# Lows of groups 2 and 3 and of batch 1 by TensorE and ScalarE, statistics first on VectorE, the third job's maxima at beats 5 to 12

## Chip, cores and metric

One Trainium2 chip, all 8 NeuronCores. Each core runs the same program on its own order of the four batches and writes a slice of 256 of the 2048 rows. The metric is device time in microseconds, that of the slowest core. Engines: TensorE (PE), VectorE (DVE), ScalarE (ACT), GpSimd (POOL), SyncE (SP, which issues most DMAs).

## The reference

Two layers of cross-attention and a mixture of experts over x (4 batches, 512 rows, 128 features) and a context of 154 rows of 96 features per batch:

```python
x = x + _L0_xattn_ref(_layernorm(x), ctx, ctx, Wq, bq, Wk, bk, Wv, bv, Wo, bo)   # 16 heads of 8
x = x + _L0_ffn_ref(_layernorm(x), wg, W, b)                                     # 8 experts, one each, limited places
x = x + _L1_xattn_ref(_layernorm(x), ctx, Wq, Wk, Wv, Wo, bo)                    # 8 heads of 64
x = x + _L1_ffn_ref(_layernorm(x), gate_w, bias_e, up_w, down_w, shared_up, shared_down)
```

The first attention is computed for all four batches on every core, because the places of the experts are counted over all rows; the rest is done for the core's own 256 rows. The change touches the first attention:

```python
q = (query @ Wq + bq).reshape(B, Nq, 16, 8)
k = (key @ Wk + bk).reshape(B, Nk, 16, 8)
attn = softmax(einsum('bqhd,bkhd->bhqk', q, k) * SCALE)
```

## The kernel before

Everything is written by hand, engine by engine, with semaphores between them; each engine runs its own instructions in the order written. `banks` is PSUM, eight banks of 512 columns (`ps[0]` to `ps[7]`).

**Parts of a query.** Queries and keys are kept in f16 as a high part and a low part: high = f16(q + bias), low = (q + bias) - high, both written as f16. The product of a group of 4 heads sums high x high, high x low and low x high in one contraction. A batch has 4 groups. Batch 0 is handled *directly*: the projection gives all parts at once in PSUM (`DIRECT_BANK`), ScalarE writes what is to be taken off (`direct_high`, L440, tile `qh`), and VectorE writes the difference straight into the stacked queries `qst` (tile `asked`, L1153). Batches 1 to 3 take the projection of `queries` (L667), ScalarE's high part (`query_high`, L453), VectorE's low part (`query_low`, L1122, tile `qp`), three DMA writes to DRAM and two reads back that stack the parts (`write_queries`, `stack_queries`; semaphores `q_st2` to `q_st7`, one for each job from the third on).

**Jobs and beats.** A job is half a batch (two groups of heads), so there are 8 jobs; a batch's rows are 4 tiles of 128. For each job `k` PE first makes 8 *maxima* (`maximum(k, m)`, two products of 308 columns each, L727), VectorE takes the maximum over the keys (L1162, 616 columns), PE transposes the 8 results (L775), ScalarE writes their negative (`negm`, L509), and a DMA puts it into `qst`, so that the later scores come out already lowered by the maximum. Then come 10 *scores* (L741), each exponentiated by ScalarE (L486), three *units* of products with the values (L754), and the normalisation. Two score banks and two pairs of maxima banks alternate: maximum `t` waits for VectorE to have done `t - 2`, score `t` for the exponential of `t - 2`.

The order of all this is one loop over *beats*, which each engine walks on its own. Beat 10k is the first score of job k. `MAX_AT` puts the maxima of job k at beats 10k - 18 to 10k - 9, so those of job 2 at 2, 3, 4, 6, 7, 8, 10 and 11; the transpose of the maxima is at 10k - 7 and `negm` at 10k - 6. Between them stand the products of context and value weights (`VALUES_AT`, L658, 36 columns each), the transposes of normalised rows (`TURN_AT`, L641), the queries of the next batch (`QUERIES_AT`, `HIGH_AT`, `LOW_AT`) and row statistics on VectorE (`STATS_AT`; POOL makes 1/sqrt and, for batches 1 to 3, the normalised rows). The first maximum stands at beat -18; what comes before it is a start-up written out line by line. `stay_awake` (L611) issues products of zeros while PE has nothing to do.

**SP's queue** walks the jobs: wait for `negm` of job k, issue its DMA, then for k < 3 the three writes and two reads of batch k + 1's queries, then loads for later stages.

## Time and profile before

| | |
|---|---|
| median of 3 runs | 164.04 us (163.9 to 164.56) |
| the profiled execution | 163.97 us |
| its span (first to last instruction, slowest core) | 162.2 us (core 6) |
| spans of the eight cores | 157.8 to 162.2 us |
| granted PE clock, mean over a core's span | 0.958 (cores 5, 6) to 0.999 (core 2) |
| busy on core 6 | PE 148.5, DVE 108.5, ACT 84.5, POOL 32.1 us |

Times within the profile are microseconds from the first instruction of a core. The granted clock is a share of full speed; it is taken from the profile's records for a stretch. Starts of rows are exact; ends of PE's products are modelled, so a group's length contains the tail of its last product, and the start of the next row tells more. Two cores are read: core 6, the slowest, and core 2, whose clock stayed up.

### The profile page before, as it was taken

How to read it: one execution, taken by the hardware profiler on the slowest of the kernel's cores; microseconds unless marked ns; L12 is line 12 of the kernel's file. 1: busy time of each engine (PE TensorE's matmuls, PEld its weight loads, DVE VectorE, ACT ScalarE, POOL GpSimd, SP SyncE). 2: the span in 40 equal slices, each digit the busy share in tenths (PEclk: the TensorE clock that was granted, in tenths of full speed). 3: DMA queues.
4: the chain of work that ended last, by engine and by line, in shares of the span. 5: the costliest groups of instructions: out<-in, count | busy, mean ns of one | idle time of the engine just before them, and what ended most of it. 6: DMA issues, size and time to landing. Idle time of an engine off the chain costs nothing.

```text
span 162.2 us, 2733 instructions; the slowest of 8 cores (157.8 to 162.2 us)
## 1 busy us (share of the span) xinstructions
PE 148.5 (92%) x950; PEld 84.7 (52%) x952; DVE 108.5 (67%) x303; ACT 84.5 (52%) x185; POOL 32.1 (20%) x39
## 2 busy tenths in 40 slices
PE   7399979998999998999979999899999999999992
PEld 2154368573434434343334462432369688987782
DVE  5759495398888678598785974254446677354883
ACT  3041631214867677576655756878512449514930
POOL 8702970009290057000100000000000120001000
PEclk9999995576999999999999999999999999999999
DMA  5851140024005945504022053000000000000001
GB/s 135 182 163 46 42 79 11 4 52 144 2 4 100 320 133 177 223 0 138 19 44 112 0 158 113 6 4 0 0 0 4 0 0 0 4 0 0 2 4 32
DMA packets 7549, 9.96 MB, mean 61 GB/s; under 512 B 2056, under 2 KB 6144, under 8 KB 7408
## 3 DMA queue, kind: packets, MB, share of 16 engines
q1 hardware_dynamic: 6976, 9.33, 19.6%
q10 hardware_dynamic: 560, 0.46, 1.2%
q8 instruction: 8, 0.13, 0.3%
q14 instruction: 5, 0.04, 0.1%
HBM read 8.06 MB, written 1.67 MB: 60 GB/s over the span
## 4 chain that ended last, share of the span: by engine, by line
PE 75%; DVE 11%; ACT 4%; issue 3%; DMA 3%; SPq 1%; DVEq 0%; ACTq 0%
PE banks L754 14%; PE banks L741 9%; PE banks L727 9%; PE banks L611 4%; DVE mx L1162 4%; PE banks L658 4%; PE banks L1045 3%; PE banks L980 3%; PE banks L954 3%; PE banks L1074 2%; PE banks L679 2%; PE banks L919 2%; PE banks L667 2%; DMA asked<-q_parts 2%; DVE v L1127 2%
## 5 line engine op out<-in xcount | busy, mean ns | idle before, releaser
L1162 DVE TENSOR_REDUCE mx<-banks 128x4 f32<-128x616 f32 x64 | 49.0, 796 | 17.4 <-PE banks L727 17.2
L486 ACT ACTIVATE pt<-banks 128x512 f32<-128x512 f32 x80 | 45.4, 594 | 18.9 <-PE banks L741 18.8
L741 PE MATMUL banks<-asked,keys 128*128 128x512 f16 x80 | 30.8, 393 | 0.8 <-ACT pt L486 0.4
L727 PE MATMUL banks<-keys,asked 128*128 128x308 f16 x128 | 29.5, 321 | 2.1 <-DVE mx L1162 1.8
L754 PE MATMUL banks<-pt,v 128*32 128x512 f32 x192 | 25.6, 605 | 0.0
L727 PEld LDWEIGHTS banks<-keys,asked 128*128 128x128 f16 x128 | 12.6, 106 | 15.0 <-DVE mx L1162 4.9
L741 PEld LDWEIGHTS banks<-asked,keys 128*128 128x128 f16 x80 | 8.2, 104 | 19.9 <-ACT pt L486 13.9
L405 POOL TENSOR_TENSOR rstd<-ve,consts_f 128x2 f32<-128x2 f32 x3 | 2.2, 719 | 73.8 <-DVE ve L1110 57.6
L611 PE MATMUL banks<-zeros 128*128 128x512 bf16 x34 | 11.2, 486 | 1.2 <-DVE zeros L1125 1.2
L658 PEld LDWEIGHTS banks<-wkv,ctx_wide 112*128 112x128 f32 x64 | 10.0, 236 | 0.4
L658 PE MATMUL banks<-wkv,ctx_wide 112*128 112x36 f32 x64 | 9.6, 307 | 0.0
L381 POOL TENSOR_SCALAR xn<-xs,mv,rstd 128x128 f32<-128x128 f32 x12 | 9.4, 793 | 0.3
L515 ACT ACTIVATE oT<-banks 128x512 f32<-128x512 f32 x8 | 4.8, 597 | 8.1 <-PE banks L754 8.1
L373 POOL TENSOR_TENSOR rstd<-ve,consts_f 128x4 f32<-128x4 f32 x4 | 4.1, 1035 | 24.1 <-DVE ve L1110 24.1
L611 PEld LDWEIGHTS banks<-zeros 128*128 128x128 bf16 x36 | 4.2, 119 | 7.2 <-issue 4.6
L402 POOL TENSOR_SCALAR xr<-xr,w_first_s 128x2048 f32<-128x2048 f32 x1 | 5.4, 5447 | 9.9 <-DMA xr<-xT 9.9
L754 PEld LDWEIGHTS banks<-pt,v 128*32 128x32 f32 x192 | 3.8, 108 | 6.3 <-issue 3.9
L1263 DVE TENSOR_TENSOR mxr<-banks,lnT 128x256 f32<-128x256 f32 x8 | 3.3, 422 | 5.5 <-PE banks L811 5.2
L463 ACT ACTIVATE v<-banks 128x144 f32<-128x144 f32 x8 | 1.9, 302 | 7.4 <-PE banks L658 7.4
L782 PE MATMUL banks<-consts_f,oT 128*128 128x128 f32 x32 | 4.9, 276 | 0.2 <-ACT oT L515 0.2
L919 PE MATMUL banks<-w_late_s,mxr 128*128 128x128 f32 x32 | 4.9, 288 | 0.0
L980 PE MATMUL banks<-v,pt 128*128 128x130 f32 (+1 forms) x40 | 4.8, 271 | 0.0
(201 smaller groups left out, 222.0 us busy)
## 6 DMA issues: line engine op xcount, KB each, us to landing
w_late_s<-w_late SPq DMA_DIRECT2D x4, 596.0 KB, 4.3
q_parts<-qp SPq DMA_DIRECT2D x9, 128.0 KB, 2.3
asked<-q_parts SPq DMA_DIRECT2D x6, 192.0 KB, 3.3
...
```

Of the source, the lines that this page charges most:

```text
L381: g.tensor_scalar(xn[:, b, i, :], xs[:, t, :], mv[:, t, 0:1], rstd[:, t:t + 1], ALU.subtract, ALU.mult).then_inc(s["ln_xnp"], 1)
L402: g.tensor_scalar(xr[:], xr[:], bo0c, None, ALU.add).then_inc(s["xr_bias"], 1)
L486: a.activation(pt0[:, t % PT, :], ps[SCORES[t % 2]], ACT.Exp, scale=SCALE0).then_inc(s["a_exp"], 1)
L611: mm(ps[bank], zeros[:, 0:P], zeros[:], start=True, stop=True)
L658: last = mm(ps[VALUES_BANK[b]][:, w * n:(w + 1) * n], ctx_wide[:, b, WINDOW_AT[w]:WINDOW_AT[w] + P], wv0[:, WINDOWS[w][1]], start=True, st ...
L727: last = mm(ps[MAXIMA[t % 2] + r][:, 0:2 * NK], qst[:, b, g, i * P:(i + 1) * P], kst[:, key_at(b, g), r * 2 * NK:(r + 1) * 2 * NK], start= ...
L741: mm(ps[SCORES[t % 2]], kst[:, key_at(b, g), j * P:(j + 1) * P], qst[:, b, g, :], start=True, stop=True).then_inc(s["a_s"], 1)
L754: last = mm(ps[VALUES][c:c + VW, :], v0[:, k // 2, 2 * (k % 2) + g, 2 * ENTRY[j, z]:2 * ENTRY[j, z] + 2] .rearrange("p a w -> p (a w)"), p ...
L782: last = transpose(ps[VALUES][:, q * P:(q + 1) * P], oT[:, k % 2, q * P:(q + 1) * P], ident)
L919: last = mm(ps[6 + q][:, 0:D], mxr[:, e, q * P:(q + 1) * P], weT[:, e, :], start=False, stop=(e == E0 - 1))
L980: last = mm(ps[g][:, f * (HD1 + 1):(f + w) * (HD1 + 1)].rearrange("p (w d) -> p w d", w=w), pt1[:, i, c * P:(c + 1) * P], v1[:, WINDOW[j]: ...
L1162: v.reduce_max(mx[:, k % 2, :, m % 2, m // 2].rearrange("p (r a) -> p r a", r=2), banks[:, at:at + 2, 0:2 * NK].rearrange("p r (a k) -> p ...
```

## The change

- **Direct lows of groups 2 and 3** of batch 0 leave VectorE. PE multiplies the high part by a negative identity (`minus`, written once by ScalarE) and adds it to the projection that is still in PSUM; ScalarE then writes the sum with its bias into `qst`. `qh` gets a place for each of the four groups, so ScalarE's highs no longer wait for VectorE's lows.
- **The low of batch 1** is done in the same way, at beat -7.
- **VectorE's start-up**: statistics of batch 0 stand ahead of the keys' subtractions and the scaling of its rows ahead of the keys' stacking; the statistics of batch 2 stand after the two remaining direct lows instead of at beat -7; those of batch 3 go from beat 3 to beat 2.
- **The third job's maxima** stand at beats 5 to 12, one in each.
- The three last loads share a semaphore (`ld_tail`, three waits on it), and one semaphore each that nobody waits for is dropped.

```diff
 MAX_AT = [-18, -17, -16, -14, -13, -12, -10, -9]
+THIRD_MAX_AT = [-15, -14, -13, -12, -11, -10, -9, -8]
-STATS_AT = {-7: 2, 3: 3}
+STATS_AT = {2: 3}
+DIRECT_LOW, LOW1, LOW1_OUT = 2, -7, -7
+SUBTRACT_AT, SUBTRACTED_AT = {2: -18, 3: -17}, {2: -17, 3: -16}
-QUERIES_AT, HIGH_AT, LOW_AT = {-9: 1, 7: 2, 17: 3}, {-8: 1, 8: 2, 18: 3}, {-8: 1, 9: 2, 19: 3}
+QUERIES_AT, HIGH_AT, LOW_AT = {-9: 1, 7: 2, 17: 3}, {-8: 1, 8: 2, 18: 3}, {9: 2, 19: 3}
...
+def maxima_at(beat):
+    return [(k, m) for k in range(JOBS) for m, at in enumerate(THIRD_MAX_AT if k == 2 else MAX_AT)
+            if JT * k + at == beat]
...
@@ ScalarE @@
+            a.activation(minus[:], ident, ACT.Copy, scale=-1.0).then_inc(s["minus"], 1)
...
             def direct_high(g):
                 act.wait_ge(s["qd_ps"], g + 1)
-                if g >= 2:
-                    act.wait_ge(s["qd_lo"], g - 1)
-                a.activation(qh[:, g % 2, :], ps[DIRECT_BANK[g]][0:KR, :], ACT.Identity, bias=bqm[0:KR, g:g + 1],
+                a.activation(qh[:, g, :], ps[DIRECT_BANK[g]][0:KR, :], ACT.Identity, bias=bqm[0:KR, g:g + 1],
                              scale=lowq[0:KR]).then_inc(s["qd_hi"], 1)
+
+            def direct_low(g):
+                act.wait_ge(s["qd_sub"], g - DIRECT_LOW + 1)
+                a.activation(qst[0:KR, 0, g, :], ps[DIRECT_BANK[g]][0:KR, :], ACT.Identity, bias=bqg[0:KR, g:g + 1])\
+                    .then_inc(s["qd_low2"], 1)
...
+                if beat == LOW1_OUT:
+                    act.wait_ge(s["q1_sub"], 1)
+                    a.activation(qp[:, 1, 1, :], ps[QUERIES_BANK[1]][:], ACT.Identity, bias=bq0).then_inc(s["q0_lo"], 1)
...
@@ TensorE, in the loop over beats, after the maxima @@
+                for g, at in SUBTRACT_AT.items():
+                    if beat == at:
+                        pe.wait_ge(s["minus"], 1)
+                        pe.wait_ge(s["qd_hi"], g + 1)
+                        mm(ps[DIRECT_BANK[g]][0:KR, :], minus[0:KR, 0:KR], qh[:, g, :], start=False, stop=True,
+                           skip_group_check=True).then_inc(s["qd_sub"], 1)
+                if beat == LOW1:
+                    pe.wait_ge(s["q0_hi"], 1)
+                    mm(ps[QUERIES_BANK[1]][:], minus[:], qp[:, 1, 0, :], start=False, stop=True,
+                       skip_group_check=True).then_inc(s["q1_sub"], 1)
...
@@ VectorE @@
+            dve.wait_ge(s["ld_x0"], 16)
+            stats(0, 0, QT, 0)
             for n in range(2):
                 dve.wait_ge(s["kd_hi"], n + 1)
                 tt(kk[:, 2 * n:2 * n + 2, :].rearrange("p g k -> p (g k)"), ps[2 + n][0:KR, 0:2 * NK],
                    kh[:, 2 * n:2 * n + 2, :].rearrange("p g k -> p (g k)"), ALU.subtract).then_inc(s["kd_lo"], 1)
-            dve.wait_ge(s["ld_x0"], 16)
-            stats(0, 0, QT, 0)
+            dve.wait_ge(s["ld_cf0"], 16)
+            scaled(0, 0, QT, 0)
...
-            for g in range(NG0):
+            for g in range(DIRECT_LOW):
                 dve.wait_ge(s["qd_hi"], g + 1)
-                stt(qst[0:KR, 0, g, :], ps[DIRECT_BANK[g]][0:KR, :], bqg[0:KR, g:g + 1], qh[:, g % 2, :],
+                stt(qst[0:KR, 0, g, :], ps[DIRECT_BANK[g]][0:KR, :], bqg[0:KR, g:g + 1], qh[:, g, :],
                     ALU.add, ALU.subtract).then_inc(s["qd_lo"], 1)
+            dve.wait_ge(s["ld_x2"], 16)
+            stats(0, 2 * QT, QT, 2)
```

VectorE (DVE) from the direct lows (tile `asked`) to the maxima of job 2, before (`mx` is a maximum, `st`, `mv` and `ve` are statistics, `qp` the low of batch 1):

```order
L1153 SCALAR_TENSOR_TENSOR asked<-banks,w_first_s,qh 96x512 [waits qd_hi,ld_wf0]
L1153 SCALAR_TENSOR_TENSOR asked<-banks,w_first_s,qh 96x512 [waits qd_hi] x3
L1162 TENSOR_REDUCE mx<-banks 128x4 [waits a_m] x9
L1122 SCALAR_TENSOR_TENSOR qp<-banks,w_first_s,qp 128x512 [waits q0_hi]
L1162 TENSOR_REDUCE mx<-banks 128x4 [waits a_m]
L1105 BN_STATS st<-xs 128x6 [waits ld_x2]
L1105 BN_STATS st<-xs 128x6 x3
L1108 BN_AGGR mv<-st 128x2 [waits v_chain]
L1108 BN_AGGR mv<-st 128x2 x3
L1110 TENSOR_SCALAR ve<-mv 128x4 [waits v_chain]
L1162 TENSOR_REDUCE mx<-banks 128x4 [waits a_m] x6
```

The same stretch after:

```order
L1184 SCALAR_TENSOR_TENSOR asked<-banks,w_first_s,qh 96x512 [waits qd_hi,ld_wf0]
L1184 SCALAR_TENSOR_TENSOR asked<-banks,w_first_s,qh 96x512 [waits qd_hi]
L1136 BN_STATS st<-xs 128x6 [waits ld_x2]
L1136 BN_STATS st<-xs 128x6 x3
L1139 BN_AGGR mv<-st 128x2 [waits v_chain]
L1139 BN_AGGR mv<-st 128x2 x3
L1141 TENSOR_SCALAR ve<-mv 128x4 [waits v_chain]
L1195 TENSOR_REDUCE mx<-banks 128x4 [waits a_m] x16
L1136 BN_STATS st<-xs 128x6 [waits ld_x3]
```

Two of the four lows are gone, the statistics stand ahead of the first maximum, and the 16 maxima of jobs 0 and 1 follow one another.

PE from its first maximum (L727 before, L749 after) to the fourth, before (`consts_f,xn` are the transposes of rows, `wkv,ctx_wide` the products of 36 columns):

```order
L727 MATMUL banks<-keys,asked 128x308 [waits kd_st,qd_lo,qst_zero,kones_st]
L727 MATMUL banks<-keys,asked 128x308
L727 MATMUL banks<-keys,asked 128x308 [waits qd_lo]
L727 MATMUL banks<-keys,asked 128x308
L658 MATMUL banks<-wkv,ctx_wide 128x36 [waits qd_lo,ctx_pad]
L658 MATMUL banks<-wkv,ctx_wide 128x36 x3
L727 MATMUL banks<-keys,asked 128x308 [waits a_mx]
L727 MATMUL banks<-keys,asked 128x308
L658 MATMUL banks<-wkv,ctx_wide 128x36 x4
L727 MATMUL banks<-keys,asked 128x308 [waits a_mx]
L727 MATMUL banks<-keys,asked 128x308
```

The same stretch after:

```order
L749 MATMUL banks<-keys,asked 128x308 [waits kd_st,qd_lo,qst_zero,kones_st]
L749 MATMUL banks<-keys,asked 128x308
L879 MATMUL banks<-qh,minus 96x512 [waits qd_hi,minus]
L749 MATMUL banks<-keys,asked 128x308 [waits qd_lo]
L749 MATMUL banks<-keys,asked 128x308
L879 MATMUL banks<-qh,minus 96x512 [waits qd_hi,minus]
L680 MATMUL banks<-wkv,ctx_wide 128x36 [waits qd_lo,ctx_pad]
L680 MATMUL banks<-wkv,ctx_wide 128x36 x3
L749 MATMUL banks<-keys,asked 128x308 [waits a_mx]
L749 MATMUL banks<-keys,asked 128x308
L680 MATMUL banks<-wkv,ctx_wide 128x36 x4
L749 MATMUL banks<-keys,asked 128x308 [waits a_mx]
```

The two products with `minus` stand behind the first and the second maximum; the second waits for ScalarE's fourth high, and the values' products are queued behind it.

PE from beat 2 on, before (`asked,keys` are scores, `consts_f,mx` is the transpose of the maxima; the wait on `q_st2` is the stacked queries of batch 1):

```order
L741 MATMUL banks<-asked,keys 128x512 [waits a_exp]
L727 MATMUL banks<-keys,asked 128x308 [waits qst_zero_late,a_mx,k_st,q_st2]
L727 MATMUL banks<-keys,asked 128x308
L741 MATMUL banks<-asked,keys 128x512 [waits a_exp]
L727 MATMUL banks<-keys,asked 128x308 [waits a_mx]
L727 MATMUL banks<-keys,asked 128x308
L775 MATMUL banks<-consts_f,mx 32x128 [waits a_neg,a_mx]
L741 MATMUL banks<-asked,keys 128x512 [waits a_exp]
L727 MATMUL banks<-keys,asked 128x308 [waits a_mx]
L727 MATMUL banks<-keys,asked 128x308
L741 MATMUL banks<-asked,keys 128x512 [waits a_exp]
```

PE from beat 2 on, after:

```order
L763 MATMUL banks<-asked,keys 128x512 [waits a_exp] x2
L797 MATMUL banks<-consts_f,mx 32x128 [waits a_neg,a_mx]
L763 MATMUL banks<-asked,keys 128x512 [waits a_exp] x2
L749 MATMUL banks<-keys,asked 128x308 [waits qst_zero_late,a_mx,k_st,q_st2]
L749 MATMUL banks<-keys,asked 128x308
L663 MATMUL banks<-consts_f,xn 128x128 [waits ln_xnp,a_neg,ln_T0]
L663 MATMUL banks<-consts_f,xn 128x128 [waits ln_xnp] x3
L763 MATMUL banks<-asked,keys 128x512 [waits a_exp]
```

The first maximum of job 2, with its wait on `q_st2`, stands behind three scores more than before.

## Rows read from the trace of the kernel before

**Rows 1.** The page, granted clock in tenths by slice of 4.06 us.

```profile
PEclk9999995576999999999999999999999999999999
```

**Rows 2.** Cores: span and mean granted clock.

```profile
core 2: 157.8 us, clock 0.999
core 6: 162.2 us, clock 0.958
```

**Rows 3.** Timeline of PE on core 6: start, length, line, shape, idle before.

```profile
11.08 4.35 PE L611 MATMUL banks<-zeros 128*128 128x512 bf16 x13
15.27 0.60 PE L641 MATMUL banks<-consts_f,xn 128*128 128x128 f32 x4
...
20.06 0.69 PE L727 MATMUL banks<-keys,asked 128*128 128x308 f16 x4
...
22.58 0.44 PE L727 MATMUL banks<-keys,asked 128*128 128x308 f16 x2 [1.01 <-DVE mx L1162]
...
25.66 3.47 PE L658 MATMUL banks<-wkv,ctx_wide 112*128 112x36 f32 x16
...
40.70 0.65 PE L727 MATMUL banks<-keys,asked 128*128 128x308 f16 x2
...
51.78 0.38 PE L741 MATMUL banks<-asked,keys 128*128 128x512 f16 x1
```

**Rows 4.** Windows of core 6: busy us by engine, granted clock, DMA share, GB/s.

```profile
24.00:26.00 2.00, 2.00 (x12) 1.58 (x10) 1.41 (x2) 0.96 (x3) 0.00 (x0) 0.53 0.25 41
36.00:38.00 2.00, 1.31 (x9) 0.95 (x10) 2.00 (x3) 0.66 (x3) 1.77 (x2) 0.94 0.49 135
38.00:40.00 2.00, 1.92 (x7) 0.86 (x6) 1.52 (x3) 0.90 (x2) 2.00 (x4) 0.50 0.47 145
40.00:42.00 2.00, 1.90 (x9) 0.67 (x7) 1.49 (x3) 1.29 (x3) 1.37 (x7) 0.71 0.20 52
```

**Rows 5.** Timeline of PE on core 2.

```profile
14.31 1.01 PE L641 MATMUL banks<-consts_f,xn 128*128 128x128 f32 x4 [0.37 <-DVE xn L1117]
...
19.52 0.69 PE L727 MATMUL banks<-keys,asked 128*128 128x308 f16 x4
...
22.04 0.44 PE L727 MATMUL banks<-keys,asked 128*128 128x308 f16 x2 [1.01 <-DVE mx L1162]
...
33.84 0.38 PE L741 MATMUL banks<-asked,keys 128*128 128x512 f16 x1
34.05 0.44 PE L727 MATMUL banks<-keys,asked 128*128 128x308 f16 x2
...
36.50 0.44 PE L727 MATMUL banks<-keys,asked 128*128 128x308 f16 x2 [1.09 <-DMA asked<-q_parts]
...
39.09 0.38 PE L741 MATMUL banks<-asked,keys 128*128 128x512 f16 x1
...
47.37 0.38 PE L741 MATMUL banks<-asked,keys 128*128 128x512 f16 x1
```

**Rows 6.** Timeline of DVE on core 2: lows, low of batch 1, statistics, maxima.

```profile
18.02 3.25 DVE L1153 SCALAR_TENSOR_TENSOR asked<-banks,w_first_s,qh 96x512 f16<-96x512 f32 x4 [1.69 <-ACT qh L440]
...
29.04 0.74 DVE L1122 SCALAR_TENSOR_TENSOR qp<-banks,w_first_s,qp 128x512 f16<-128x512 f32 x1
...
30.40 0.86 DVE L1105 BATCH_NORM_STATS2 st<-xs 128x6 f32<-128x128 f32 x4
...
31.79 4.32 DVE L1162 TENSOR_REDUCE mx<-banks 128x4 f32<-128x616 f32 x6
```

**Rows 7.** Timeline of ACT on core 2: direct highs, high of batch 1, negm.

```profile
17.15 3.35 ACT L440 ACTIVATE qh<-banks,w_first_s,consts_f 96x512 f16<-96x512 f32 x4 [1.19 <-PE banks L679]
...
28.03 0.69 ACT L453 ACTIVATE qp<-banks,w_first_s 128x512 f16<-128x512 f32 x1 [0.90 <-PE banks L667]
29.06 0.27 ACT L509 ACTIVATE negm<-banks 32x128 f16<-32x128 f32 x1 [0.34 <-PE banks L775]
```

**Rows 8.** Timeline of ACT on core 6: negm of job 0.

```profile
33.14 0.27 ACT L509 ACTIVATE negm<-banks 32x128 f16<-32x128 f32 x1 [0.55 <-PE banks L775]
```

More of the change, by code:

```diff
@@ L198, in build @@
         kh, kk = sb("kh", [KR, NG0, NK], F16), sb("kk", [KR, NG0, NK], F16)
-        qh = sb("qh", [KR, 2, NQ], F16)
+        qh = sb("qh", [KR, NG0, NQ], F16)
+        minus = sb("minus", [P, P], F16)
         qp = sb("qp", [P, B, 2, NQ], F16)
@@ L287, in build @@
             for n in ("ln_ve", "ln_rs", "ln_xn", "ln_xT", "ln_T"):
+                if (n, k) == ("ln_xn", 2):
+                    continue
                 s[f"{n}{k}"] = es.enter_context(nc.semaphore(f"{n}{k}"))
@@ L352, in _ @@
                 if k == WL_PARTS + 2:
-                    sp.dma_start(wkv1[:], w_kv1).then_inc(s["ld_wkv1"], 16)
-                    sp.dma_start(cbs[:], cb.bitcast(BF16)).then_inc(s["ld_cb"], 16)
-                    sp.dma_start(bes[:], be).then_inc(s["ld_be"], 16)
+                    sp.dma_start(wkv1[:], w_kv1).then_inc(s["ld_tail"], 16)
+                    sp.dma_start(cbs[:], cb.bitcast(BF16)).then_inc(s["ld_tail"], 16)
+                    sp.dma_start(bes[:], be).then_inc(s["ld_tail"], 16)
             sp.wait_ge(s["r3"], OT)
@@ L493, in _ @@
                     turned(TURNED_AT[beat])
+                for g, at in SUBTRACTED_AT.items():
+                    if beat == at:
+                        direct_low(g)
                 if beat in HIGH_AT:
                     query_high(HIGH_AT[beat])
+                if beat == LOW1_OUT:
+                    act.wait_ge(s["q1_sub"], 1)
+                    a.activation(qp[:, 1, 1, :], ps[QUERIES_BANK[1]][:], ACT.Identity, bias=bq0).then_inc(s["q0_lo"], 1)
                 if 0 <= beat < JT * JOBS:
@@ L628, in turn_in @@
                 if b == 1:
-                    pe.wait_ge(s["qd_lo"], NG0)
+                    pe.wait_ge(s["qd_low2"], 2)
                 if b == 2:
@@ L682, in keys1 @@
             def keys1():
-                pe.wait_ge(s["ld_wkv1"], 16)
+                pe.wait_ge(s["ld_tail"], 48)
                 pe.wait_ge(s["a_exp"], JT * JOBS)
@@ L840, in _ @@
                     score(beat)
-                for m, at in enumerate(MAX_AT):
-                    if (k := job_at(beat, at)) is not None:
-                        if k == 0 and m < 2:
-                            pe.wait_ge(s["qd_lo"], m + 1)
-                        if k == 1 and m == 0:
-                            pe.wait_ge(s["qd_lo"], NG0)
-                        if k >= 2 and m == 0:
-                            pe.wait_ge(s[f"q_st{k}"], 16)
-                            if k == 2:
-                                pe.wait_ge(s["k_st"], 16 * GH)
-                                pe.wait_ge(s["qst_zero_late"], 1)
-                        maximum(k, m)
+                for k, m in maxima_at(beat):
+                    if k == 0 and m < 2:
+                        pe.wait_ge(s["qd_lo"], m + 1)
+                    if k == 1 and m == 0:
+                        pe.wait_ge(s["qd_low2"], 2)
+                    if k >= 2 and m == 0:
+                        pe.wait_ge(s[f"q_st{k}"], 16)
+                        if k == 2:
+                            pe.wait_ge(s["k_st"], 16 * GH)
+                            pe.wait_ge(s["qst_zero_late"], 1)
+                    maximum(k, m)
+                for g, at in SUBTRACT_AT.items():
+                    if beat == at:
+                        pe.wait_ge(s["minus"], 1)
[6 more added lines that the diff above has]
+                       skip_group_check=True).then_inc(s["q1_sub"], 1)
                 for (b, half), at in VALUES_AT.items():
@@ L1212, in _ @@
                     first_choice(k // 2)
-                for m, at in enumerate(MAX_AT):
-                    if (k := job_at(beat, at)) is not None:
-                        maximum(k, m)
+                for k, m in maxima_at(beat):
+                    maximum(k, m)
                 if beat in STATS_AT:
```

12 lines of the change are left out of this document (5 added, 7 removed).

## The prediction

> **What bounds the kernel now.** The page first: TensorE's (PE's) clock is granted in full except in the seventh to tenth of the 40 slices of the span, some 24 to 41 us [rows 1]. The cores next, since the time is that of the slowest: core 6, with a mean clock of 0.958, ends at 162.2, core 2, with 0.999, at 157.8 [rows 2]. So the kernel is PE's work plus what the start-up loses, and the slowest core loses most. I call F the start of the first maximum (first row of L727 on PE): 20.06 on core 6, 19.52 on core 2 [rows 3, 5]. From the 15th score (beat 14) to the end the two take the same: 162.2 - 51.78 = 110.4 and 157.8 - 47.37 = 110.4 [rows 2, 3, 5]. All that the change can move lies before that score: F + 31.7 on core 6, F + 27.9 on core 2.
>
> Third, what PE does there. On core 6 it stands idle 1.01 us at F + 1.5 (waiting for VectorE's first maximum), between products of 36 columns (L658) that keep PE's row busy but stream little [rows 3]; the granted clock is 0.53 from 24 to 26 us (0.5 is the 1.2 GHz level, 1.00 the 2.4 GHz one) [rows 4], and it comes back in the ninth slice, at about 34 [rows 1]. Sixteen L658 take 3.47 us there [rows 3]. It falls a second time at 37.8 and is low for 3.4 us (0.12 of 36-38, 2.0 of 38-40, 1.16 of 40-42, in us) [rows 4]. Core 2 has the same idle microsecond [rows 5] and keeps its clock. So the stretch after F is near the edge: which cores fall is luck of their phase, but with eight cores some do, and they set the time.
>
> Fourth, the wait that ends last on a core that keeps its clock: core 2's PE waits 1.09 us for the stacked queries of batch 1 before the third job's first maximum, 36.50 = F + 16.98 [rows 5]. Their chain starts at the job-0 maxima on ScalarE (negm, 29.06 + 0.27 = 29.33, [rows 7]) and takes 7.17 us through SP's queue (negm's own DMA, three writes, two reads back). The same point is 40.70 = F + 20.64 on core 6 [rows 3].
>
> **The change part by part.** *Statistics of batch 0 ahead of the keys' subtractions.* Normalised rows come some 2 us earlier on VectorE. On core 6 nothing waits for them: 13 dummy products fill PE from 11.08 and the transposes start at 15.27 with no idle before them [rows 3]. The gain there is 0. On core 2 the transposes waited 0.37 us [rows 5], and the waits between them go too, so up to 1 us there, on a core that doesn't set the time. The keys' low part for the DRAM write moves behind the four row scalings but ends about when it did.
>
> *Two direct lows off VectorE, statistics of batch 2 on in their place.* VectorE had four lows in 3.25 us and its first maximum behind them, so at about 18.02 + 3.25 = 21.2, F + 1.7 [rows 6]. Now: two lows (half of 3.25, 1.6), then statistics, 30.40 to 31.79 = 1.39 [rows 6]. Removed 1.6, added 1.4: the first maximum starts at about F + 1.45, 0.2 earlier. PE instead gets two subtractions of 512 f16 columns. No row shows this form; the nearest, a score of 128x512 f16, starts the next instruction 0.21 us on at full clock (33.84 to 34.05) and lasts 0.38 [rows 5], so 0.21 to 0.38 each, and I take 0.21. The second one waits for ScalarE's fourth high, 17.15 + 3.35 = 20.50 on core 2 = F + 1.0 [rows 7], and the values' products are queued behind it; they start at F + 1.3 instead of F + 0.55 and fill what was the idle microsecond up to the third maximum at about F + 2.3 (before F + 2.5). The two lows on ScalarE (0.69 each by its high of batch 1 [rows 7]) end near F + 2.3, and the transposes of batch 1 which now wait for them come only after the fourth maximum, F + 3.7. Cost on the path: 0. Bound if that cover is gone: 2 x 0.38 of PE.
>
> *What the clock does then.* Between F and the fall at 24 us PE now streams two more products of 512 columns, and the hole of 1.01 us becomes two of 0.2 to 0.3. I expect the fall at 24 us to go. Worth: core 6 reaches the third job's first maximum at F + 20.64, core 2 at F + 16.98, so 3.66 us.
>
> *Low of batch 1 by PE and ScalarE.* VectorE loses 0.74 [rows 6]; PE gets one product more (0.21), but it waits for the high (28.03 + 0.69 on core 2 [rows 7]), and job 0's maxima transpose is queued behind it, and ScalarE writes the low ahead of negm, 0.69. Before, the high ended at 28.72 and negm started at 29.06. Now: high at about F + 8.7, product, low to F + 9.8, negm to F + 10.05, against F + 9.81: negm is 0.25 later although VectorE is ahead. Bounds: 0 (the maxima come so much earlier that the high does too) to 0.9 (product 0.21 and low 0.69 in full). SP then issues what it did. So the stacked queries land at F + 10.05 + 7.17 = F + 17.2.
>
> *Maxima of jobs 0 and 1 without statistics and low among them.* Rows 6 show 0.74 and 1.39 between them. Six maxima in 4.32 are 0.72 each: with 16 of them from F + 1.45, and PE's 36-column products between, the first score comes at about F + 12.6 (before F + 14.3 on core 2 [rows 5]). That gains nothing by itself, since the stacked queries come at F + 17.2 all the same.
>
> *Third job's maxima at beats 5 to 12.* That is what turns it into time: scores 3, 4 and 5 now run ahead of the wait. From the third job's first maximum to score 6 it was 39.09 - 36.50 = 2.59 us [rows 5]; now only that maximum (0.26) and batch 2's transposes (0.43) are left with their score, 0.9. Gain 1.7. But beats 6 to 13 hold two maxima more than before: from score 6 to score 14 8.28 us (39.09 to 47.37) become 8.28 + 2 x 0.26 + 0.3 = 9.1, the 0.3 for the two maxima of beat 12, whose 0.72 each on VectorE the next beat's has to wait for. VectorE's eight maxima and batch 2's low (6.5 us) fit under PE's 7.4 of beats 6 to 12.
>
> *The new hole.* In beats 2 to 5 PE has four scores of 0.21 each and a small transpose, then waits until F + 17.2: nearly 1.7 us idle out of 3.6. That is emptier than core 6's stretch of 34 to 38 (PE 1.31 of 2.0 busy at 36-38), which ended in the fall at 37.8 [rows 4]. I expect the clock to fall there on the late cores, just as the third job begins. Price: 3.4 us at half speed is 1.7 at most, when PE is the bound; before, core 6's own second fall cost 11.08 - 10.87 = 0.2 from that maximum to score 14. Bounds 0 to 1.7. Beats 5 to 9 are solid PE work now, so I take 1.6.
> The Trainium skill, page "TensorE: Matmul & The Clock Gate", section "HAM oscillation — how this bites in real kernels", tells of a loop in which PE waits for a DMA between bursts, is throttled in the wait and runs the next burst cold; by that rule this change swaps one throttled stretch for another, and without the rule the sum would be 1.6 us lower. Core 6's fall at 37.8 agrees with it; core 2's wait of 1.09 us for a DMA, with its clock kept, does not.
>
> **The sum**, on core 6 at the profiled 163.97 us (span 162.2 and 1.77 around it; the median of the runs is 164.04): F stays 20.06. Third job's first maximum at F + 17.25 = 37.3 instead of 40.70: -3.4 (3.66 of clock, less 0.25 for negm). From there to score 14: 0.9 + 9.1 + 1.6 = 11.6 instead of 11.1: +0.5. The rest, 110.4, is unchanged. -2.9: 161.1 us.
>
> **The rivals.**
> A, no fall in the new hole (chance 0.15): the 1.6 stays off, 159.4 us. For it: core 2's wait in rows 5.
> B, the early fall stays on some core (0.14): the stretch after F still has 36-column products and small holes, so the two subtractions may not do. The chain up to negm then runs at half speed as now, and the gain is -0.9 (1.7 less 0.8) with negm 0.25 to 1.4 later: 163.3 to 164.5, the same as before. Against it: core 2 keeps its clock with less in that stretch than the change puts there.
> C, slower (0.10): the early fall stays and negm sits behind the low. At half speed the product waits for a late high, and negm moves from 33.14 + 0.27 on core 6 [rows 8] to an end at about 34.85 (product 0.43, low 0.69, wait between), 1.4 later. Then -0.9 + 1.4 and the fall of the new hole, 1.6, on top: +2.1, 166.1 us. It decides from the point where the early fall is kept and the new one comes as well; either alone leaves no loss.
> D, the change doesn't do what it says (0.06): VectorE's relief is only 0.2 us at F, so if the third maximum slips by what the second subtraction waits, the hole at F is as wide as before; with the advance of beats 2 to 5 lost too, 164.0.
>
> **How the numbers follow.** The forecast, early fall gone and a later one on some core, has 0.55: 161.1, by itself 160.3 to 162.3 (negm's bounds 0 to 0.9, the low stretch 0.8 to 1.7). The range has to hold 8 in 10: A's 159.4 with a little below it, up to most of B: 159.0 to 164.3. A measurement of this kernel can tell about 0.5% from no change, that is below 163.2 or above 164.9. Faster: the forecast, A, and a little of B, 0.74. Same: most of B and D, 0.16. Slower: C, 0.10.
>
> **What would show it.** Right: a granted clock of 1.00 between 22 and 34 us on every core; no idle of a microsecond after F; negm no more than 0.3 later after F; PE's longest early wait before the first maximum of the third job, at about F + 17.2, with four scores ahead of it; the clock low for some 3 us just after, on some cores only. Wrong: a fall at F + 4 on cores 5 or 6 (B or C); no fall after F + 12 anywhere (A); a score 14 later than F + 29; or waits of PE for VectorE's maxima in beats 6 to 13 of over a microsecond in all, since then eight maxima in a row are too dense.

## The result and the profile after

| | before | after |
|---|---|---|
| median of 20 runs | 164.02 us (161.96 to 165.19) | 162.43 us (161.35 to 175.3) |
| ratio, 95% interval | | 0.9914 (0.9887 to 0.994) |
| profiled execution | 163.97 us | 163.14 us |
| spans of the eight cores | 157.8 to 162.2 us | 157.0 to 161.3 us |

A second set of 6 runs, beside three of the experiments (set 3 below), gave 162.09 us, 0.9877 (0.9849 to 0.9906). Faster, then, by 0.9 to 1.2%, where 161.1 us (1.8%) had been forecast: the direction is right, the size is missed by 1.3 us, and the time lies within the range. Ratios and counts of runs, here and below, leave out the runs marked as slow, which takes out up to 21 of 29 runs of the kernel before and at most 2 of any other kernel, so the kernels are compared with one another by the medians of all their runs, where the kernel before had 164.0 to 164.5 in every set.

The cores of the changed kernel (span, mean granted clock), beside [rows 2]:

```profile
core 0: 157.8 us, clock 1.000
core 1: 160.5 us, clock 0.989
core 2: 157.2 us, clock 0.989
core 3: 161.0 us, clock 0.979
core 4: 157.0 us, clock 0.989
core 5: 160.1 us, clock 0.989
core 6: 161.3 us, clock 0.958
core 7: 159.3 us, clock 0.989
```

Cores 0, 2 and 4 keep their clock from F on (the 0.989 of cores 2 and 4 comes from a low stretch ahead of F). Core 6 still has the fall a few microseconds after F, called early here. Cores 1, 5 and 7 have one fall at 37 us, called late, and core 3 one of twice the length. The windows of core 1, then of core 6 (columns as in [rows 4]), show the two kinds; the last one is core 0 at the place of core 1's fall:

```profile
36.00:38.00 2.00, 0.56 (x5) 0.51 (x5) 0.54 (x6) 0.97 (x3) 1.27 (x2) 0.93 0.57 180
38.00:40.00 2.00, 2.00 (x11) 1.03 (x13) 1.01 (x2) 1.08 (x2) 2.00 (x3) 0.50 0.00 0
40.00:42.00 2.00, 2.00 (x12) 0.49 (x5) 0.56 (x1) 0.21 (x1) 0.89 (x2) 0.71 0.00 0
```

```profile
22.00:24.00 2.00, 2.00 (x13) 1.77 (x13) 1.38 (x2) 0.64 (x3) 1.90 (x3) 0.64 0.15 34
24.00:26.00 2.00, 2.00 (x12) 1.79 (x10) 1.51 (x2) 0.44 (x1) 1.92 (x4) 0.50 0.00 0
```

```profile
36.00:38.00 2.00, 0.70 (x6) 0.67 (x7) 0.59 (x5) 0.82 (x3) 1.42 (x2) 1.00 0.50 149
```

PE is busy 0.56 of the 2 us in which core 1's clock falls, and 0.70 of them on core 0, which keeps it. In 4 of 18 runs some core has a mean clock under 0.97, as here only core 6 with its early fall; before, cores 5 and 6 both had it. In 9 of the 18 the slowest core has 0.988 or 0.989 and ends at 160.2 to 160.8. So what sets the end now is most often a core like core 1, with one late fall. Timelines of PE, core 1 and then core 0, answering to [rows 3, 5]:

```profile
20.05 0.43 PE L749 MATMUL banks<-keys,asked 128*128 128x308 f16 x2
22.25 0.44 PE L749 MATMUL banks<-keys,asked 128*128 128x308 f16 x2
...
37.46 0.47 PE L749 MATMUL banks<-keys,asked 128*128 128x308 f16 x2 [1.44 <-DMA asked<-q_parts]
...
49.19 0.38 PE L763 MATMUL banks<-asked,keys 128*128 128x512 f16 x1
...
56.53 0.39 PE L763 MATMUL banks<-asked,keys 128*128 128x512 f16 x1 [0.86 <-DMA asked<-negm]
```

```profile
19.56 0.43 PE L749 MATMUL banks<-keys,asked 128*128 128x308 f16 x2
...
22.09 0.44 PE L749 MATMUL banks<-keys,asked 128*128 128x308 f16 x2 [0.21 <-DVE mx L1195]
...
37.30 0.44 PE L749 MATMUL banks<-keys,asked 128*128 128x308 f16 x2 [1.43 <-DMA asked<-q_parts]
...
47.41 0.38 PE L763 MATMUL banks<-asked,keys 128*128 128x512 f16 x1
```

After F, core 1 reaches the third job's first maximum at 17.41 (predicted 17.25), score 14 at 29.14 (28.85), and its end at 160.5 - 20.05 = 140.45 (139.25). By score 14 it is 0.3 late. The other 0.9 stands in the last row: score 20 waits 0.86 us for the transfer of the third `negm`. Core 5 waits 0.79 there. Core 7, with one late fall and without the wait, ends at F + 139.5, so even with the latest F of the eight, 20.05, it would end at 159.6, under the 160.2 to 160.8 above. Core 7 of the kernel before had such a wait too, in a row that the prediction does not use:

```profile
54.48 0.39 PE L741 MATMUL banks<-asked,keys 128*128 128x512 f16 x1 [0.85 <-DMA asked<-negm]
```

It cost nothing then, because cores 5 and 6 ended 3.6 and 3.7 us later.

One thing in the profile after I had not thought of. VectorE on core 0, from the end of the statistics of batch 2 to the first maxima, and the row of GpSimd beside it:

```profile
20.41 0.38 DVE L1139 BATCH_NORM_AGGREGATE mv<-st 128x2 f32<-128x6 f32 x4
20.83 1.18 DVE L1141 TENSOR_SCALAR ve<-mv 128x4 f32<-128x4 f32 x1
20.91 1.50 DVE L1195 TENSOR_REDUCE mx<-banks 128x4 f32<-128x616 f32 x2
```

```profile
19.33 2.65 POOL L399 MEMSET asked<- 32x3072 uint32 x1
```

`ve` takes 1.18 us for four elements a partition; in the start-up it takes 0.17. It ends at 22.01, and GpSimd's zeroing of the late part of `asked` at 21.98. VectorE's first maximum starts 0.1 us ahead of the prediction, at F + 1.35, but PE gets on only when `ve` is through. On the eight cores `ve` takes 0.68 to 1.76 us.

### The profile page after: what moved, and what is told of

It is laid out like the page before. It is cut to its first block, busy times and chain, and to the rows that moved or that the text cites. A ratio compares the mean times of both kernels' runs of the same rounds, so it can differ in the third digit from the quotient of the medians.

```text
span 161.3 us, 2742 instructions; the slowest of 8 cores (157.0 to 161.3 us)
## 1 busy us (share of the span) xinstructions
PE 146.9 (91%) x955; PEld 83.0 (51%) x955; DVE 106.6 (66%) x300; ACT 86.2 (53%) x189; POOL 32.1 (20%) x39
## 4 chain that ended last, share of the span: by engine, by line
PE 70%; DVE 13%; DMA 7%; ACT 4%; issue 3%; SPq 1%; DVEq 0%; ACTq 0%
PE banks L776 12%; PE banks L749 9%; PE banks L763 8%; PE banks L633 4%; PE banks L680 4%; DMA asked<-negm 4%; DVE mx L1195 3%; PE banks L1076 3%; PE banks L1011 3%; PE banks L985 3%; PE banks L1105 2%; PE banks L950 2%; DMA asked<-q_parts 2%; DVE v L1158 2%; PE banks L689 2%
## 5 line engine op out<-in xcount | busy, mean ns | idle before, releaser
L763 PE MATMUL banks<-asked,keys 128*128 128x512 f16 x80 | 29.9, 383 | 1.0 <-ACT pt L502 0.4
L749 PE MATMUL banks<-keys,asked 128*128 128x308 f16 x128 | 28.7, 315 | 2.3 <-DMA asked<-q_parts 1.2
L749 PEld LDWEIGHTS banks<-keys,asked 128*128 128x128 f16 x128 | 12.5, 107 | 14.1 <-DVE mx L1195 4.0
L633 PE MATMUL banks<-zeros 128*128 128x512 bf16 x36 | 11.8, 479 | 1.2 <-DVE zeros L1156 1.2
L465 ACT ACTIVATE lnT<-banks 128x512 f32<-128x512 f32 x4 | 2.4, 597 | 5.5 <-PE banks L663 5.5
```

The source lines that it names most:

```text
L633: mm(ps[bank], zeros[:, 0:P], zeros[:], start=True, stop=True)
L749: last = mm(ps[MAXIMA[t % 2] + r][:, 0:2 * NK], qst[:, b, g, i * P:(i + 1) * P], kst[:, key_at(b, g), r * 2 * NK:(r + 1) * 2 * NK], start= ...
L763: mm(ps[SCORES[t % 2]], kst[:, key_at(b, g), j * P:(j + 1) * P], qst[:, b, g, :], start=True, stop=True).then_inc(s["a_s"], 1)
```

## The experiments

The question was where 1.3 us of the forecast went. My theory: (1) GpSimd's zeroing holds `ve`, so the hole after F stays open on some cores; (2) the low of batch 1 in front of `negm` lengthens the wait for the stacked queries, and that wait makes the late fall. Rivals: `ve` or the low are not what PE waits for; the late fall comes from the whole stretch of scores. "Early" and "late" count the cores with such a fall in the profiled execution.

| kernel | set | runs | median us | ratio (95%) | early, late |
|---|---|---|---|---|---|
| after | | 20 | 162.43 | 0.9914 (0.9887 to 0.994) | 1, 4 |
| after, again | 3 | 6 | 162.09 | 0.9877 (0.9849 to 0.9906) | 1, 3 |
| e1b_memset_last | 1 | 12 | 161.90 | 0.9925 (0.9875 to 0.9974) | 0, 6 |
| e2_stats2_ahead | 1 | 12 | 161.88 | 0.995 (0.9902 to 0.9997) | 0, 7 |
| e3_negm_first | 1 | 6 | 160.24 | 0.9887 (0.9772 to 1.0001) | 1, 0 |
| e4_fill_hole | 1 | 12 | 160.93 | 0.9892 (0.9825 to 0.9958) | 1, 0 |
| c3_stats_and_negm | 2 | 6 | 159.45 | 0.9772 (0.9715 to 0.9829) | 0, 0 |
| c5_vector_low | 3 | 6 | 159.53 | 0.9726 (0.9692 to 0.9759) | 0, 0 |
| u1_lows_on_vector | 2 | 10 | 163.78 | 1.0018 (0.9965 to 1.0071) | 5, 0 |
| u2_low1_on_vector | 2 | 4 | 161.05 | 0.9867 (0.9762 to 0.9972) | 1, 0 |
| u3_keys_first | 3 | 6 | 167.34 | 1.0177 (1.0138 to 1.0217) | 6, 4 |
| e5_third_as_before | 2 | 10 | 163.44 | 0.9988 (0.9947 to 1.0029) | 1, 8 |
| c6_load_later | 3 | 5 | 169.95 | 1.035 (1.0326 to 1.0374) | see there |

Of the three sets the changed kernel itself ran in the third only; the kernel before had medians of 164.50, 164.49 and 164.19 in the three sets and 164.02 beside the change. So a difference of under half a microsecond from the change shows nothing in sets 1 and 2.

**The zeroing behind the rows of batch 2.**

```diff
-            pool.wait_ge(s["ln_xnp"], QT)
-            g.memset(asked[KR:, NG0 * NQ // 2:].bitcast(U32), 0).then_inc(s["qst_zero_late"], 1)
-            pool.wait_ge(s["qst_zero_late"], 1)
             rows_scaled(2)
             pool.wait_ge(s["ln_xnp"], 2 * QT)
+            g.memset(asked[KR:, NG0 * NQ // 2:].bitcast(U32), 0).then_inc(s["qst_zero_late"], 1)
+            pool.wait_ge(s["qst_zero_late"], 1)
```

> GpSimd's zeroing of the late part of the stacked queries (tile asked, 2.65 us long) stands behind the rows of batch 2 instead of ahead of them; nothing else moves. Theory H: that write holds VectorE's last statistics instruction of batch 2 (ve, 1.18 us on core 0 and 1.38 on core 6, 0.17 elsewhere), so VectorE's first maximum ends a microsecond late. Then ve goes back to about 0.17, the third maximum on TensorE starts at F + 2.2 to 2.3 instead of F + 2.53, negm and the stacked queries come 0.2 to 0.5 earlier, and the ratio to the kernel before is 0.986 to 0.990 (0.9914 with the change as it is). Rival N: ve is long because of its own chain of waits, the zeroing only happens to end beside it: ve stays at 1.2 to 1.4 and the ratio at 0.991. Rival M: ve is freed, but the zeroing now runs beside the first maxima and slows those: the maxima grow from 0.72 and nothing is won.

VectorE, then GpSimd, on core 0:

```profile
20.58 0.38 DVE L1138 BATCH_NORM_AGGREGATE mv<-st 128x2 f32<-128x6 f32 x4
21.00 0.17 DVE L1140 TENSOR_SCALAR ve<-mv 128x4 f32<-128x4 f32 x1
21.08 2.21 DVE L1194 TENSOR_REDUCE mx<-banks 128x4 f32<-128x616 f32 x3
```

```profile
25.58 2.65 POOL L400 MEMSET asked<- 32x3072 uint32 x1
```

`ve` is 0.17 on all eight cores: the hold is shown (theory H), and N is out. The maxima beside the moved zeroing keep their length (five in 3.63 us from 26.80 on, as from 26.96 on with the change), so M is out. The third maximum stands at F + 2.20 on every core, without a wait (2.20 to 3.11 with the change), `negm` starts at F + 9.95, no core of the profiled execution has the early fall, and none of 11 runs has a core with a mean clock under 0.97. But the late fall is on six cores, the median moves by 0.2 to 0.5 only, and the ratio expected from H, 0.986 to 0.990, was not reached (0.9925): the worst cores are gone, the usual end stays.

**Statistics of batch 2 ahead of the direct lows.**

```diff
             stats(0, QT, QT, 1)
+            dve.wait_ge(s["ld_x2"], 16)
+            stats(0, 2 * QT, QT, 2)
             dve.wait_ge(s["ld_wf0"], 16)
             for g in range(DIRECT_LOW):
...
-            dve.wait_ge(s["ld_x2"], 16)
-            stats(0, 2 * QT, QT, 2)
```

> Only the statistics of batch 2 on VectorE move: ahead of the two direct lows, into the time in which VectorE waits for the first direct high. Theory H (VectorE's first maximum comes too late, which costs the hole after F and then delays negm): VectorE's first maximum starts about F + 0.3 instead of F + 1.35, the third maximum on TensorE at F + 2.1 to 2.3 with no wait, negm at about F + 10.0 instead of F + 10.53, the early fall of the clock becomes rarer: ratio 0.984 to 0.989 (0.9914 as it is). Rival N: TensorE and ScalarE set negm (the second subtraction, the transposes of batch 1, the high and the low), so VectorE's relief is worth nothing after F: negm stays at F + 10.5, ratio 0.991. Rival L: the statistics end late where the rows of batch 2 come late, and push the direct lows and F themselves back: F later by up to 1.4, ratio 0.995 to 1.000.

VectorE on core 0 (F = 19.32); its first maximum now waits for PE:

```profile
16.16 0.17 DVE L1141 TENSOR_SCALAR ve<-mv 128x4 f32<-128x4 f32 x1
17.83 1.53 DVE L1186 SCALAR_TENSOR_TENSOR asked<-banks,w_first_s,qh 96x512 f16<-96x512 f32 x2 [1.50 <-ACT qh L451]
19.79 1.51 DVE L1195 TENSOR_REDUCE mx<-banks 128x4 f32<-128x616 f32 x2 [0.42 <-PE banks L749]
```

Statistics of 1.4 us fit into the idle time ahead of the lows, so L is out. H is right up to the third maximum (F + 2.16) and on the early fall, which is gone; its ratio, 0.984 to 0.989, was not reached. The first maximum comes 0.9 us sooner than in the experiment ahead (F + 0.46 against 1.34), and `negm` still starts at F + 9.90, 0.05 sooner: from there VectorE's relief is worth nothing, as N says, though at F + 9.9 and not at N's 10.5. The next candidate before `negm` is the low of batch 1.

**`negm` ahead of the low of batch 1.**

```diff
-DIRECT_LOW, LOW1, LOW1_OUT = 2, -7, -7
+DIRECT_LOW, LOW1, LOW1_OUT = 2, -6, -5
```

> Only the low of batch 1 moves: TensorE's subtraction stands a beat later, behind the transpose of job 0's maxima, and ScalarE's low behind negm. Theory L (the low of batch 1 in front of the maxima's transpose delays negm, by 0.2 of TensorE and 0.69 of ScalarE): negm ends 0.7 to 0.9 earlier, F + 9.6 to 9.8; the reading back of the stacked queries is then set by whichever comes last, negm's transfer or the low's three writes, and the first maximum of job 2 comes 0.2 to 0.8 earlier: ratio 0.987 to 0.990. Rival W: the low's own write is the last to start, so the stacked queries come when they did or later by the 0.3 that negm now stands ahead of it: ratio 0.991 to 0.994, and only negm's transfer is earlier.

ScalarE on core 1 with the change, then ScalarE and PE on core 1 here:

```profile
29.40 0.69 ACT L517 ACTIVATE qp<-banks,w_first_s 128x512 f16<-128x512 f32 x1 [0.48 <-PE banks L883]
29.99 0.25 ACT L531 ACTIVATE negm<-banks 32x128 f16<-32x128 f32 x1
```

```profile
29.09 0.27 ACT L531 ACTIVATE negm<-banks 32x128 f16<-32x128 f32 x1 [0.34 <-PE banks L797]
```

```profile
36.66 0.44 PE L749 MATMUL banks<-keys,asked 128*128 128x308 f16 x2 [0.44 <-DMA asked<-q_parts]
```

Theory L: on core 1 (F = 19.64) `negm` starts at F + 9.45 instead of F + 9.94 (core 1 with the change), the wait for the stacked queries is 0.19 to 0.44 us instead of 1.18 to 1.72, and no core has the late fall. Of the microsecond by which core 1's wait shrinks, the earlier queries are 0.4 (F + 17.02 instead of 17.41); the other 0.6 is a later first score (F + 13.30 instead of 12.68). The median falls by 1.9 to 2.2 us, and 4 of the 6 runs are faster than any of the change's 26. One core of eight has an early fall; `ve` is still held here, 1.05 to 1.93 us.

**Products of zeros in the hole.**

```diff
                     if k >= 2 and m == 0:
+                        if k == 2:
+                            stay_awake(6, 5)
                         pe.wait_ge(s[f"q_st{k}"], 16)
```

> Five products of zeros of 512 columns (about 1.07 us at full clock) stand in front of TensorE's wait for the stacked queries of batch 1, nothing else changes. Theory C (the idle stretch of 1.4 us before the third job's first maximum makes the clock fall on the late cores, which costs 1.2 to 2.2 us there): the single fall at 37 us is gone on cores 1, 5 and 7, those cores end at 158.0 to 158.5, and the ratio is 0.980 to 0.986. Rival E: the fall comes from the whole stretch of scores and small transposes of beats 0 to 5, or from the early fall, and the filling doesn't keep it: ratio 0.990 to 0.992. Rival D: on cores on which the stacked queries come early the products stand in the way and cost up to 0.5 us: ratio 0.992 to 0.995.

PE on core 0:

```profile
35.70 1.24 PE L633 MATMUL banks<-zeros 128*128 128x512 bf16 x5
37.34 0.44 PE L749 MATMUL banks<-keys,asked 128*128 128x308 f16 x2 [0.40 <-DMA asked<-q_parts]
```

The queries land as late as with the change (F + 17.6 to 18.1 on six cores and 18.8 on core 4; 17.4 to 18.1 with the change on cores without the early fall), and the late fall is gone on all eight cores: the fall hangs on PE standing idle there, C, and E is out. PE still waits 0.35 to 0.52 us behind the products on seven cores, so there they do not stand in the way, and D is out too. The gain (1.2 to 1.5 us) is less than C's numbers: five cores wait at score 20, up to 1.42 us. Core 2, with an early fall, ends last in the profiled execution, at 160.8, but only 1 of 11 runs has such a core, so that does not set the median.

**Both single edits at once**, `negm` first and statistics ahead:

> Both single edits at once: statistics of batch 2 ahead of the two direct lows on VectorE, and the low of batch 1 behind the maxima's transpose on TensorE and behind negm on ScalarE. Theory S (two separate causes: the statistics instruction ve, held by GpSimd's zeroing, brings the early fall after F; the low in front of negm makes the wait for the stacked queries 1.4 us, which brings the late fall): no core has a granted clock below 0.97, first maximum of job 2 at F + 16.6 to 17.0, F to end 137.3 to 137.8 on every core, slowest core 157.5 to 158.0, median 159.3 to 159.9 us (162.43 with the change as it is). Rival T (the shorter stretch up to the first score opens the wait again: score 0 at F + 12.65 instead of F + 13.3, so TensorE stands 0.8 us or more before the third job): the late fall is back on some cores, slowest core 159 to 160, median 161 to 162 us.

ScalarE, then PE, on core 0 (F = 18.57):

```profile
26.71 0.69 ACT L469 ACTIVATE qp<-banks,w_first_s 128x512 f16<-128x512 f32 x1 [0.90 <-PE banks L689]
27.74 0.27 ACT L531 ACTIVATE negm<-banks 32x128 f16<-32x128 f32 x1 [0.34 <-PE banks L797]
28.55 0.69 ACT L517 ACTIVATE qp<-banks,w_first_s 128x512 f16<-128x512 f32 x1 [0.55 <-PE banks L883]
```

```profile
35.28 0.44 PE L749 MATMUL banks<-keys,asked 128*128 128x308 f16 x2 [0.42 <-DMA asked<-q_parts]
```

Theory S holds: no fall after F on any core; `negm` at F + 9.17, the third job at F + 16.6 to 17.2, and 159.45 us, 2.6 to 3.0 under the change. F to the end is 137.2 to 138.7; the two cores at 138.6 and 138.7 wait 0.89 and 1.43 us at score 20.

**Who makes the low of batch 1** matters no more then. First that low alone back on VectorE, then with the statistics ahead:

```diff
-DIRECT_LOW, LOW1, LOW1_OUT = 2, -7, -7
+DIRECT_LOW, LOW1, LOW1_OUT = 2, None, None
-... {9: 2, 19: 3}
+... {-8: 1, 9: 2, 19: 3}
```

> Only the low of batch 1 is undone: VectorE makes it at beat -8, 0.74 us, TensorE and ScalarE have none of it. Theory L (the low on TensorE and ScalarE costs negm about 0.4 to 0.7): negm starts at F + 9.4 to 9.6 instead of F + 10.0 to 10.3, the stacked queries come by F + 17.0, the wait before the third job falls below a microsecond and the late fall becomes rare: median 160.2 to 161.2 us. Rival V (VectorE's maxima are what negm waits for, so 0.74 more there costs the same): negm at F + 10.0 to 10.5 and the median at 162.0 to 162.8.

> Two single edits at once: statistics of batch 2 ahead of the two direct lows, and the low of batch 1 back on VectorE at beat -8. It differs from c3_stats_and_negm only in who makes that low, and when. Theory N (with negm ahead of it, where the low is made no longer matters): negm starts at F + 9.2, the first maximum of job 2 at F + 16.6 to 16.9, median 159.2 to 159.9 us (159.45 for c3_stats_and_negm). Rival V (0.74 us more on VectorE delays the maxima and the first score): 160.0 to 161.0 us. Rival G (the low's write goes out a microsecond sooner from VectorE than from behind negm): first maximum of job 2 at F + 16.2 or earlier, median 158.8 to 159.2 us.

The first gave 161.05 us: `negm` starts at F + 9.2 to 9.7 on five cores, and the late fall is gone (L). So this part of the change costs some 1.0 to 1.4 us by itself, by four runs that lie from 159.5 to 161.9. The second gave 159.53 us, `negm` at F + 9.17, the third job at F + 16.6 to 17.0: N, the same as `c3_stats_and_negm` within 0.1 us, which is less than two sets can tell apart.

**The direct lows back on VectorE**, with the statistics of batch 2 at beat -7 again:

```diff
-STATS_AT = {2: 3}
-DIRECT_LOW, LOW1, LOW1_OUT = 2, -7, -7
-SUBTRACT_AT, SUBTRACTED_AT = {2: -18, 3: -17}, {2: -17, 3: -16}
+STATS_AT = {-7: 2, 2: 3}
+DIRECT_LOW, LOW1, LOW1_OUT = 4, -7, -7
+SUBTRACT_AT, SUBTRACTED_AT = {}, {}
...
-                    pe.wait_ge(s["qd_low2"], 2)
+                    pe.wait_ge(s["qd_lo"], NG0)
```

> Only the direct lows of groups 2 and 3 are undone: all four on VectorE, the statistics of batch 2 back at beat -7; the low of batch 1, the third job's maxima and the order of batch 0's statistics stay as changed. Theory E (the two subtractions on TensorE and VectorE's shorter queue are what took the early fall away on most cores): TensorE waits about a microsecond at F + 1.5 again, a third to a half of the late cores have the clock fall at 22 to 25 us, the median is 163.5 to 165 us. Rival V (the early fall depends on the start-up ahead of F, on batch 0's statistics): it stays as rare as with the change, and the median is 162.0 to 162.8.

```profile
22.54 0.44 PE L749 MATMUL banks<-keys,asked 128*128 128x308 f16 x2 [1.01 <-DVE mx L1193]
```

That row (PE, core 0) is the old one again, 1.01 us, on all eight cores; five have the early fall, two more one at 31 us, every one of 8 runs has a core with a mean clock under 0.97, and the median is 163.78 us. Theory E: this part, with VectorE's statistics in its place, is what takes the early fall away on most cores. What the two lows and what the statistics do of it was not separated.

**VectorE's start-up as before** (keys first):

```diff
-            dve.wait_ge(s["ld_x0"], 16)
-            stats(0, 0, QT, 0)
             for n in range(2):
                 dve.wait_ge(s["kd_hi"], n + 1)
...
-            dve.wait_ge(s["ld_cf0"], 16)
-            scaled(0, 0, QT, 0)
+            dve.wait_ge(s["ld_x0"], 16)
+            stats(0, 0, QT, 0)
...
+            dve.wait_ge(s["ld_cf0"], 16)
+            scaled(0, 0, QT, 0)
             dve.wait_ge(s["ld_x1"], 16)
             stats(0, QT, QT, 1)
```

> Only VectorE's start-up is undone: the keys' subtractions first, then the statistics of batch 0, and the rows of batch 0 scaled behind the stacking of the keys, as before the change. Theory P (the prediction's step: nothing waits for the rows of batch 0 on the slowest cores, which start their first maximum at 19.5 to 20.1 all the same): median within 0.5 us of the changed kernel's, 162.0 to 162.9 us; a core whose first maximum stood at 18.57 may move to 19.2. Rival F (the early start sets when the transposes and with them the clock's rise come, and the slowest core's first maximum moves too): F 0.5 to 1 us later on all cores, median 163.0 to 163.6 us.

Neither P nor F: 167.34 us, 5.25 more than the change. F is where it was (18.57 to 19.83). GpSimd, VectorE and PE on core 0:

```profile
20.72 2.65 POOL L399 MEMSET asked<- 32x3072 uint32 x1
```

```profile
21.09 2.31 DVE L1141 TENSOR_SCALAR ve<-mv 128x4 f32<-128x4 f32 x1
```

```profile
23.48 0.59 PE L749 MATMUL banks<-keys,asked 128*128 128x308 f16 x2 [1.33 <-DVE mx L1195]
```

The statistics of batch 1 end 1.4 us later, so do GpSimd's rows and its zeroing (20.72 to 23.37; with the change 19.33 to 21.98), and `ve` is held until 23.40. The third maximum comes at F + 3.65 to 3.96, after a wait of 1.33 to 1.64; six cores have the early fall, four of them the late one as well. So the part that was priced at nothing carries the rest, through GpSimd, which the prediction leaves out. It does so only because the statistics of batch 2 now stand ahead of the first maximum, where the zeroing runs; in the kernel before `ve` stood after it, and took 0.17 us. That the hold accounts for all of the 5.25 us is argued: this order with the zeroing moved away was not run.

**The third job's maxima at their old beats** (`THIRD_MAX_AT = MAX_AT`):

> Only the beats of the third job's maxima are undone (2, 3, 4, 6, 7, 8, 10, 11 again). Theory P (the prediction's step: scores 3 to 5 run ahead of the wait for the stacked queries, 1.7 us won, of which beats 6 to 13 give 0.8 back): TensorE waits 2.2 to 2.6 us at F + 17.5, score 14 comes 0.8 to 1.0 later after F on a core that keeps its clock, and the late fall is as frequent or more: median 163.2 to 164.2 us. Rival Q (the scores ahead of the wait only widen the empty stretch that makes the clock fall, and eight maxima in a row are too dense): score 14 within 0.3 of the change's, median 162.0 to 162.8 us.

PE on core 7:

```profile
33.92 0.38 PE L763 MATMUL banks<-asked,keys 128*128 128x512 f16 x1
37.37 0.70 PE L749 MATMUL banks<-keys,asked 128*128 128x308 f16 x2 [3.07 <-DMA asked<-q_parts]
```

Theory P: 163.44 us, 1.0 to 1.35 more than the change. PE waits 2.92 to 3.42 us, more than expected, and the clock falls there on all eight cores (four and three with the change), so the time holds the price of that fall besides the beats.

**The load of `xr` behind the third `negm`**, on top of `c3_stats_and_negm` (`if k == 1:` becomes `if k == 2:` ahead of the load):

> c3_stats_and_negm with one edit more: SyncE issues the load of xr behind the third negm's transfer and not ahead of it. Theory Q (what is left on three of eight cores, 0.5 to 1.4 us of TensorE waiting at the 21st score for the third negm's transfer, comes from the load that runs ahead of it on the same DMA engines): that wait is gone on all cores, F to end is 137.2 to 137.6 everywhere, median 158.6 to 159.2 us. Rival R (the third negm is late by itself or its transfer is slow now and then whatever stands ahead): the wait stays on some cores, median 159.3 to 159.7 us; or the load, now later, is waited for by GpSimd and what follows, and the time rises.

PE, then GpSimd, on core 0:

```profile
68.07 0.66 PE L823 MATMUL banks<-xr,wgc 128*32 128x128 f32 x8 [8.58 <-POOL xr L414]
```

```profile
62.48 5.44 POOL L414 TENSOR_SCALAR xr<-xr,w_first_s 128x2048 f32<-128x2048 f32 x1 [22.75 <-DMA xr<-xT]
```

Both parts hold. The wait at score 20 is gone on all eight cores (over 0.35 us on one to five cores in every other kernel here), so it does come from the 1 MB that runs ahead of `negm`. But GpSimd's addition then starts at 62.5, PE waits 8.3 to 8.9 us for it, and in that wait the clock falls for 10.2 us on all eight cores: 169.95 us. A smaller first part of that load, or another place for it, wasn't tried.

## Why the size of the prediction was wrong

The forecast path was taken: the early fall goes from the cores that set the end, and a late one comes. What failed is the step "The rest, 110.4, is unchanged": on cores 1 and 5 it is 111.3, because PE waits there for the transfer of the third `negm`. With it failed the terms for `negm` (0.25 late, measured 0.4 to 1.3) and for the statistics of batch 0 (a gain of 0).

- **Early fall goes, -3.66 us.** Mostly right: core 6 alone has it (from 22 to about 33 us); the cores that set the end usually don't. The hole was not closed as predicted: "the hole of 1.01 us becomes two of 0.2 to 0.3" holds on core 0; on cores 2, 4 and 6 it is 0.79, 0.40 and 0.41, since VectorE's `ve` is held. Rival B's row is there too, on one core. Where `ve` is held (the change in both sets, e3, e4, u2), 10 of 45 runs have a core with a mean clock under 0.97; where it is not (e1b, e2, c3, c5), none of 35.
- **Statistics of batch 0 first, "the gain there is 0".** Wrong. It brings GpSimd's zeroing forward by 1.4 us, and without it the change is 5.25 us slower than it is. The step asks only who waits for the rows of batch 0, not what GpSimd does next.
- **First maximum at F + 1.45, third at F + 2.3.** The first starts at F + 1.35, the third at F + 2.20 to 3.11.
- **`negm` 0.25 later than F + 9.81.** Mis-sized: 0.4 to 1.3 later on the seven cores without the early fall (it ends at F + 10.19 on core 1, 10.53 on core 0, 11.10 on core 2). Ahead of it stand 0.39 of PE and 0.69 of ScalarE; moving the low behind `negm` gains 0.73 (F + 9.90 to 9.17). The term set most of this off against VectorE's lead; but where VectorE was 0.9 further ahead (e2 against e1b), `negm` came 0.05 sooner.
- **Stacked queries at F + 17.2.** F + 17.4 to 18.1 on those seven cores (17.4 on cores 1 and 7, 17.7 on core 0).
- **Third job at beats 5 to 12.** Right: third job's first maximum to score 14 with no fall is 10.11 on core 0, predicted 10.0, and was 10.87 [rows 5]. Undoing it costs 1.0 to 1.35 us, but some of that is the clock. PE waits 0.42 us for the maxima of beat 12, not over a microsecond.
- **The new hole, 1.6.** Right on three of the four cores that fall: 49.19 - 37.46 = 11.73 on core 1 against 10.11 on core 0. On core 3, where the clock is low for 6.8 us, it is 13.00, so 2.9, beyond the bound of 1.7. Filling the hole takes the fall away. In the working of the price, "0.12 of 36-38" has to be 0.24 us (a mean clock of 0.94 over 2 us is 0.24 us at half speed); only so the 3.4 comes out. By the Trainium skill, "TensorE: Matmul & The Clock Gate", section "HAM oscillation — how this bites in real kernels", the burst behind a wait for a DMA runs cold. Cores 1, 3, 5 and 7 agree; cores 0, 2, 4 and 6 with waits of 1.18 to 1.43 us do not. Core 6 before, which the prediction counts for it, shows nothing of it: its PE waits for no DMA ahead of the fall at 37.8, and its third job's first maximum at 40.70 has no idle time before it [rows 3].
- **"The rest, 110.4, is unchanged."** This is the step of the sum that failed by most; the waits at score 20 are 0.86 and 0.79 us on cores 1 and 5, and on cores 0, 2, 3, 4 and 7, without them, 110.4 holds. It was taken from the two cores 2 and 6, and no reason was given that it holds on the others; core 7 had the wait of 0.85 at score 20. While one or two cores lose 4 us in the start-up, such a wait is free; when they don't, the end is the worst of eight cores that each may have a late fall and that wait.

So 161.1 + 0.3 (to score 14) + 0.9 (score 20) is 162.3 for a core like core 1, and 162.43 was measured. The waits at score 20 are read in the profiled executions; that they set the median too is worked out from the spans and clocks of the other runs.
